# Other key steps for a small network's portions and for the projection in the even units of an attention loop

### What is the reference?

```python
def mha(xin, wq, bq, wk, bk, wv, bv, wo, bo):
    ...
    scores = jnp.einsum('bshd,bthd->bhst', q, k) * (1.0 / np.sqrt(DK))
    a = jax.nn.softmax(scores, axis=-1)
    o = jnp.einsum('bhst,bthd->bshd', a, v).reshape(b, s, DH)
    return o @ wo.T + bo

def _L0_ffn_ref(hidden_states, W1, b1, W2, b2):
    h = jax.nn.relu(jnp.einsum('bsh,hi->bsi', hidden_states, W1) + b1)
    return jnp.einsum('bsi,ih->bsh', h, W2) + b2

xn = _layernorm(x, axis=-1)
x = x + _L0_attn_ref(xn, ...) + _L0_ffn_ref(xn, W1, b1, W2, b2)
```

### What was edited?

It gives the hidden portions of the even units (all but the first of each batch) other key steps, moves the projection from key step 7 to 11, and so from before portion 4 to before portion 6. On VectorE every piece of the pair's chain stands later against the portions: the two reciprocals, the attended values and the addition of the projection each behind another read than before, the check of the sums now ahead of the addition.

```diff
-HIDDEN_KTS, OUT_KTS, PROJECTION_KT = [0, 2, 3, 5, 9, 11, 12, 14], [0, 2, 4, 6, 8, 10, 12, 14], 7
+HIDDEN_KTS, OUT_KTS, PROJECTION_KT, BEFORE_PROJECTION = [0, 2, 4, 6, 8, 10, 13, 14], [0, 2, 4, 6, 8, 10, 12, 14], 11, 6
...
                             hidden_half(b, i, 0)
                             if n > 0:
                                 second_sums()
-                                invert(0)
                             hidden_half(b, i, 1)
                             if n > 0:
-                                invert(1)
+                                invert(0)
                             hidden_half(b, i, 2)
                             if n > 0:
-                                attended(b, n - 1)
+                                invert(1)
                             hidden_half(b, i, 3)
                             if n > 0:
-                                add_projection(b, n - 1)
+                                attended(b, n - 1)
                             hidden_half(b, i, 4)
                             if n > 0:
                                 check_sums(b, n - 1)
-                            for k in range(5, HB):
+                            hidden_half(b, i, 5)
+                            if n > 0:
+                                add_projection(b, n - 1)
+                            for k in range(6, HB):
                                 hidden_half(b, i, k)
...
-                        pe.wait_ge(hid2_read, HB * (HALVES * b + i) + 4)
+                        pe.wait_ge(hid2_read, HB * (HALVES * b + i) + BEFORE_PROJECTION)
...
-                    if k == 4 and i > 0:
+                    if k == BEFORE_PROJECTION and i > 0:
                         pe.wait_ge(out_read, CHUNKS2 * b + i)
```

### What did one profiled run look like?

One profiled execution on the slowest core, in us unless ns is written; L12 is line 12 of the kernel. 1 busy time (PEld: TensorE's weight loads), 2 busy tenths in 40 slices (PEclk: granted clock), 3 DMA queues, 4 the chain that ended last, 5 costly groups with the idle time before them and its releaser, 6 DMA issues.

```text
span 2529.9 us, 66513 instructions
## 1 busy us (share of the span) xinstructions
PE 2454.3 (97%) x29057; PEld 961.8 (38%) x29057; DVE 1355.8 (54%) x3059; ACT 2183.1 (86%) x2419; POOL 366.7 (14%) x315
## 2 busy tenths in 40 slices
PE   6899999999999999999999999999999999999996
PEld 4233333336633333334653333333564333333354
DVE  5344445557744444455783444444577444445576
ACT  5899999986499999997569999999656999999953
POOL 1100110003500020000450002000063001100053
PEclk9999999999999999999999999999999999999998
DMA  8200120006110030000611004000151001200001
GB/s 223 78 10 10 36 40 14 6 6 129 51 60 10 10 61 10 10 6 6 141 48 50 10 10 61 10 10 6 46 105 51 10 10 25 47 10 10 6 30 43
DMA packets 49675, 95.95 MB, mean 38 GB/s; under 512 B 7888, under 2 KB 32464, under 8 KB 48992
## 3 DMA queue, kind: packets, MB, share of 16 engines
q1 hardware_dynamic: 42880, 76.92, 11.1%
q0 software_dynamic: 6496, 14.69, 4.0%
HBM read 57.45 MB, written 34.08 MB: 36 GB/s over the span
## 4 chain that ended last, share of the span: by engine, by line
PE 87%; DVE 7%; ACT 3%; issue 1%; POOL 1%; DMA 1%; SPq 0%; DVEq 0%; ACTq 0%; POOLq 0%
PE slot L1484 34%; PE slot L1458 19%; PE slot L1244 16%; PE slot L1517 6%; PE slot L1533 5%; DVE rden L873 2%; PE slot L1362 2%; ACT p_sb L738 2%; DVE hid_one L905 1%; PE slot L1371 1%; DVE rden L866 1%; POOL p_sb L612 1%; DVE den L868 1%; PE slot L1309 1%; PE slot L1347 1%
## 5 line engine op out<-in xcount | busy, mean ns | idle before, releaser
L738 ACT ACTIVATE p_sb<-slot 128x1024 f32<-128x1024 f32 x2048 | 1904.6, 1031 | 74.5 <-PE slot L1458 74.5
L1484 PE MATMUL slot<-p_sb,v_sb 128*17 128x512 f32 x8192 | 1069.3, 596 | 8.2 <-ACT p_sb L738 8.1
L1458 PE MATMUL slot<-q_st,k_st 50*128 50x512 f16 x4096 | 621.9, 382 | 6.4 <-ACT p_sb L738 3.2
L1458 PEld LDWEIGHTS slot<-q_st,k_st 50*128 50x128 f16 x4096 | 117.1, 94 | 876.0 <-ACT p_sb L738 871.5
L917 DVE SCALAR_TENSOR_TENSOR second<-slot,second 128x256 f32<-128x256 f32 x64 | 27.2, 424 | 593.3 <-PE slot L1244 593.3
L1484 PEld LDWEIGHTS slot<-p_sb,v_sb 128*17 128x17 f32 x8192 | 181.4, 96 | 226.9 <-ACT p_sb L738 207.5
L905 DVE TENSOR_SCALAR hid_one<-slot,b_grown 128x256 f32<-128x256 f32 x256 | 123.7, 483 | 241.3 <-PE slot L1244 238.5
L1244 PE MATMUL slot<-xt_parts,w_parts 128*32 128x256 f16 x6144 | 214.8, 274 | 9.0 <-DVE hid_one L905 9.0
L1244 PE MATMUL slot<-w_parts,hid_parts 128*32 128x256 f16 x6144 | 214.7, 274 | 0.0
L1244 PEld LDWEIGHTS slot<-xt_parts,w_parts 128*32 128x32 f16 x6144 | 140.8, 96 | 121.4 <-issue 95.4
L1244 PEld LDWEIGHTS slot<-w_parts,hid_parts 128*32 128x32 f16 x6144 | 140.6, 96 | 110.7 <-issue 108.6
(11 more groups left out here) (117 smaller groups left out, 1733.7 us busy)
## 6 DMA issues: line engine op xcount, KB each, us to landing
part_dram<-p_sb SPq DMA_DIRECT2D x16, 1024.0 KB, 4.1
xn<-x SPq DMA_DIRECT2D x16, 512.0 KB, 6.2
second<-x SPq DMA_DIRECT2D x32, 256.0 KB, 3.2
ffn_dram<-second SPq DMA_DIRECT2D x32, 256.0 KB, 2.0
area<-ffn_dram SPq DMA_DIRECT2D x16, 512.0 KB, 5.1
out<-area SPq DMA_DIRECT2D x15, 512.0 KB, 3.2
k_st<-part_dram SPq DMA_DIRECT2D x24, 256.0 KB, 11.6
k_st<-part_dram POOLq DMA_DIRECT2D x48, 128.0 KB, 4.9
```

The lines of the kernel that those rows point to most:

```text
L738: act.activation(p_sb[:, n % 4, :], slot[n % 3][:, :], ACT.Exp, scale=0.25 / GROW ** 2).then_inc(exp_done, 1)
L1458: mm = pe.matmul(slot[at % 3][:, k * CHUNK:(k + 1) * CHUNK], k_st[rows_, pair, kt * P:(kt + 1) * P], q_st[rows_, pair, c_ * CHUNK:(c_ + 1) ...
L1484: mm = pe.matmul(o_bank[ROW * j:ROW * j + DK + 1, :], v_sb[:, a, kt, GH * g + j, :], p_sb[:, n % 4, (j % 2) * CHUNK:(j % 2 + 1) * CHUNK], ...
```

### How long did it take before?

| | |
|---|---|
| median of 3 runs | 2529.78 us (2529.77 to 2531.93) |
| the profiled execution's own time | 2531.42 us |
| span in the profile | 2529.9 us |
| granted TensorE clock, mean | 0.993 |
| PE busy (matmul) | 2454.3 us, 97% |
| ACT busy | 2183.1 us, 86% |
| DVE busy | 1355.8 us, 54% |
| share of the chain that ended last: PE, DVE, ACT | 87%, 7%, 3% |
| exponentials L738, 2048 of them | 1904.6 us busy |
| reciprocals L873, 64 of them | 112.1 us busy, mean 1752 ns |

### What did the forecast say?

The prediction took TensorE to bound the even units; 2529.8 us less 9.0 us of waits gave 2520.8 us, stated as 2521.5 us for small remainders, range 2517 to 2527 us.

### Did it help?

Change in run time: -0.42%.

The kernel after took 2520.24 us (median of 6 runs, 2518.31 to 2520.86) beside 2529.96 us for the kernel before on the same chip: a ratio of 0.9958, 95% interval 0.9945 to 0.9970. The profiled executions took 2520.36 us after and 2531.42 us before, with spans of 2518.7 and 2529.9 us (the profiled execution of before was 1.5 us longer than its median).

A forecast was written before the change was run, and what follows sets the result against it.

The forecast's parts named there:

- TensorE bounds the even units, which can lose about 0.3 us: Even units: TensorE busy 30.12 of 30.40 us, so at most about 0.3 us can go; odd units lose nothing.
- The 28 waits come to 9.0 us, and that is the sum: Portion 2 of 28 even units waits for VectorE's read of portion 1, 9.0 us together; the change removes it.
- The new places bring no new wait: Even units: reads, projection and portion 7 come in time at the new key steps; no size given for new waits.
- ScalarE could starve where portions crowd at steps 13, 14 and 0, and the odd unit could not take it back: Even unit's end into next unit: ScalarE starves some 0.65 us, 28 times 0.35 us net, 2539 us; slower 0.08.

### Why was the prediction right?

The main cause of the measured outcome is one wait. In an even unit of the attention loop (16 key steps) TensorE also makes eight portions of the small network's hidden layer, all into one bank, so each portion waits until VectorE has read the one before it. In 28 even units portion 2 stood one key step behind portion 1 and waited about 0.32 us until VectorE had read portion 1, because a 1.75 us reciprocal came ahead of that read. The change puts two key steps between the portions, the wait is gone, and each of these units went from 30.87 to 30.48 us. Moving portion 2 alone from key step 3 to 4, with nothing else of the change, gave the same 30.48 us in the typical even unit, and 2522.56 us for the kernel against 2531.5 us for the kernel before beside it. Putting both reciprocals ahead of the read with all new key steps kept brought a wait of 0.54 us back, made the even unit 31.06 us, and the kernel took 2537.45 us against the same 2531.5 us.

- "TensorE bounds the even units, which can lose about 0.3 us": right. TensorE was busy for all but 0.28 us of a 30.40 us window before, and after, its busy time fills the unit. ScalarE's wait for scores goes with the length of the unit: 74.5 us before, 64.5 us after, 79.1 us with the wait put back.
- "The 28 waits come to 9.0 us, and that is the sum": right in mechanism, a little small in size. The units lost 0.39 us each, 10.9 us over 28, where the wait's row says 0.32. In the timelines the records of two matmul groups overlap: the scores last 0.60 or 0.61 us in the records, yet the next group, if nothing holds it, starts 0.53 to 0.57 us after their start. Idle time is counted from the end of the record, so it misses that overlap of 0.04 to 0.08 us. In the trace of before, the scores and portion 1, then the scores and portion 2:

```profile
757.13 0.61 PE L1458 MATMUL slot<-q_st,k_st 50*128 50x512 f16 x4
757.67 0.84 PE L1244 MATMUL slot<-xt_parts,w_parts 128*32 128x256 f16 x24
...
759.30 0.60 PE L1458 MATMUL slot<-q_st,k_st 50*128 50x512 f16 x4
...
760.18 0.84 PE L1244 MATMUL slot<-xt_parts,w_parts 128*32 128x256 f16 x24 [0.28 <-DVE hid_one L905]
```

Portion 1, which nothing holds, starts 0.54 us after its scores (757.13 to 757.67), so portion 2 was due at 759.84 and 0.34 us late, not 0.28. Two other kernels agree: 0.49 us of wait (each reciprocal one read later on VectorE, with the old key steps) made the even unit 0.55 us longer than in the kernel after, and 0.54 us (both reciprocals ahead of the read) 0.58 us. The medians moved by 9.7 us and the spans by 11.2 us; the prediction added up 9.0 us and said 8.3, just under both.
- "The new places bring no new wait": right. No row of TensorE's waits grew; the projection at key step 11 and portion 7, one step behind portion 6, start on time. (The 19.55 us that the prediction calls slack is VectorE's busy time in the window of 30.40 us; 10.85 us were free.) The two-step distance had 1.2 us to spare even with a reciprocal ahead of the read, as the kernel with the new key steps and VectorE's old order showed: portion 2 due 3.7 us after portion 1, the read done 2.5 us after it, and 2519.52 us for the whole.
- "ScalarE could starve where portions crowd at steps 13, 14 and 0, and the odd unit could not take it back": this did not come. The odd units stayed at 29.63 us, and ScalarE's wait for scores fell. The price of 0.65 us that the prediction gave this rival is worked out from no row.
- What the prediction did not see: of the change's parts, one key step gives the typical even unit its whole gain, and VectorE's new order is not needed (2519.52 us without it). Whether the other key steps add something to the time stays open: the kernel with all of them and VectorE's old order took 3.0 us less than the one with a single step moved, but the intervals of the two ratios overlap. With the old key steps, each reciprocal one read later is by itself a small loss (2534.61 against 2531.5 us), as it moves the wait to the projection, which stood at key step 7 and then waited 0.49 us for VectorE's read of portion 3.

The Trainium skill, page "Perfetto Trace Analysis", section "Optimization Strategy", says to look for the gaps on the engine that limits a stretch and for what releases it, and then to make that dependence start sooner or end faster. The traces agree on the gaps: busy shares of 97% before and after tell nothing, and the row of 28 gaps names the 9.0 us that went. A third way worked here as well: with portion 2 alone moved, the read came as late as before, 1.97 us after portion 1 began, and the gap went because the next portion was due later.

The Trainium skill, page "PSUM — Partial Sum Buffer", section "PSUM bank collisions raise a hardware error", asks for semaphores by bank and quadrant and not by address. This kernel's waits agree with that rule: a portion waits for the read of the portion before it, which lies in the bank's other half. No run here took that wait away.

### What carries over to other kernels?

When a producer may only go on after a consumer's read, compare two numbers: when the next piece is due, and when the read ends with all that stands ahead of it in the consumer's program. Only the difference costs. So move the piece by one step, or move the long instruction behind the read, and then look where the moved instruction's chain has to end next: a reorder without more room may only shift the wait to the next piece, as it did here.

Where the waiting engine bounds its stretch and no new wait appears, the total of the wait's row forecasts the gain (here 9.0 us for a measured 9.7 us). It is checked better by the length of one period of the loop than by busy shares.

### What did the runs show of the hardware that was not expected?

A reciprocal over 128x256 in float32 takes VectorE 1.75 us, against 0.48 us for the read with bias and maximum from the matmul's output over the same size: 3.6 times as long, and the longest single instruction of the pair's chain here. The wait hung on where that one instruction stood: with the first reciprocal behind the read of portion 1, portion 2 no longer waited, even at its old key step.

A wait on TensorE cost 0.04 to 0.07 us more here than the profile's idle time shows (0.32, 0.49 and 0.54 us shown; 0.39, 0.55 and 0.58 us in the unit's length), as the records of back-to-back matmul groups overlap by about that much (0.04 to 0.08 us).
